# Other tick lags in the last layers, and the embedding matmul in two halves in the first attention

### What does this kernel compute?

```python
# first attention (block 0)
h = einsum('bld,ed->ble', patches, W_tok) + b_tok
q, k, v = split(h @ qkv_w.T)                       # 16 heads of 16
q, k = layernorm_per_head(q), layernorm_per_head(k)
k = k - k.mean(over tokens)
h = layernorm(h + softmax(q k' / 4) v @ proj_w.T + proj_b)
xn = rms_norm(h) * norm_scale;  scores = xn @ w_router    # routing of the next layer
...
# last feed-forward of block 2, after perm (one-hot of the routing) is known
sel   = einsum('btd,btes->besd', grouped, perm)
inner = relu(einsum('besd,esdf->besf', sel, f1) + bias)
inter = einsum('besf,esfd->besd', inner, f2)
h = layernorm(h + einsum('besd,btes->btd', inter, perm))
# attention of block 3
lam = sigmoid(h @ W + b)
s_t = lam_t * s_(t-1) + (1 - lam_t) * h_t          # per image, over 64 tokens
h = layernorm(h + s)
# feed-forward of block 3
x_scale = max|h| / 127                              # over all tokens
x_int8 = clip(round(h / x_scale), -128, 127)
h = layernorm(h + (x_int8 @ w_int8.T) * x_scale * w_scale + bias)
```

### Which lines change?

In the first attention the embedding is issued in two halves: the first three chunks of tile t + 1 between `values` and `turn_p`, the last three at the head of the tick. The turn of the normed row stands ahead of `queries_keys`, and its copy on ScalarE ahead of `squares`. In the last layers `mote_bias` and `own` are loaded first, with waits of their own; the first tile of `back` is fetched in two parts. The gate and scan ticks have other lags. The scan works on segments of 65 columns with a zero ahead of each image, and adds x(t-1) - x(t), made on GpSimd, ahead of the product with lam; the product with (1 - lam) and the clearing of a column on VectorE are gone. The turn back is now eight matmul records against the identity instead of two transposes. In the int8 ticks the clamp on GpSimd is gone, VectorE writes bf16 itself, GpSimd makes the third norm, and the lags are other ones.

```diff
@@ -461,14 +461,24 @@
 
             @block.tensor
             def _(pe):
-                def embed(t):
+                def embed(t, chunks):
+                    for c in chunks:
+                        ins = pe.matmul(X, patches[t % SLOTS_IN][:, c, :], w_tok[:, c, :], start=(c == 0),
+                                        stop=(c == PC - 1), skip_group_check=True)
+                    return ins
+
+                def first_half(t):
                     pe.wait_ge(sem(f"patches{t % SLOTS_IN}"), 16 * (t // SLOTS_IN) + 16)
                     if t >= 4:
                         pe.wait_ge(sem("xnT_copied"), t - 3)
-                    for c in range(PC):
-                        ins = pe.matmul(X, patches[t % SLOTS_IN][:, c, :], w_tok[:, c, :], start=(c == 0),
-                                        stop=(c == PC - 1))
-                    ins.then_inc(sem("embedded"), 1)
+                    embed(t, range(0, PC // 2))
+
+                def next_half(t):
+                    if t + 1 < T:
+                        first_half(t + 1)
+
+                def second_half(t):
+                    embed(t, range(PC // 2, PC)).then_inc(sem("embedded"), 1)
...
                 def turn_xn(t):
                     pe.wait_ge(sem("xn_made"), t + 1)
+                    pe.wait_ge(sem("hT_copied"), min(t + 4, T))
                     transposes(pe, halves(XNT), xn_all[:, t, :], ident[:, :], DC).then_inc(sem("xnT_made"), 1)
...
-                ticks([(0, embed), (2, turn_out), (0, turn_h), (2, project), (1, scores), (0, queries_keys), (0, values),
-                       (3, turn_xn), (1, turn_p), (0, turn_qk), (3, route_scores), (1, attend)])
+                first_half(0)
+                ticks([(0, second_half), (2, turn_out), (0, turn_h), (2, project), (1, scores), (3, turn_xn),
+                       (0, queries_keys), (0, values), (0, next_half), (1, turn_p), (0, turn_qk), (3, route_scores),
+                       (1, attend)])
...
-                ticks([(2, copy_oT), (0, copy_hT), (0, squares), (1, exponent), (0, head_guess), (0, copy_v), (3, copy_xnT),
+                ticks([(2, copy_oT), (0, copy_hT), (3, copy_xnT), (0, squares), (1, exponent), (0, head_guess), (0, copy_v),
...
-        xT = [sb(f"xT_e{p}", [P, DC, P]) for p in range(2)]
-        lam = [sb(f"lam{p}", [P, DC, P]) for p in range(2)]
-        ug = sb("ug", [P, DC, P])
-        y = [sb(f"y{p}", [P, DC * P]) for p in range(2)]
+        xT = [sb(f"xT_e{p}", [P, DC, 2, TOK + 1]) for p in range(2)]
+        lam = [sb(f"lam{p}", [P, DC, 2, TOK + 1]) for p in range(2)]
+        y = [sb(f"y{p}", [P, DC, 2, TOK + 1]) for p in range(2)]
...
-        weights = [(mote_bias, "mote_bias"), (own, "own_tok"), (w_lam, "lam_w"), (b_lam, "lam_b"), (w8, "int8_w"),
-                   (w_scale, "int8_scale"), (bias, "int8_b")]
+        weights = [(w_lam, "lam_w"), (b_lam, "lam_b"), (w8, "int8_w"), (w_scale, "int8_scale"), (bias, "int8_b")]
+        SPLIT = 12
...
+                sp.dma_start(mote_bias[:], io["mote_bias"]).then_inc(sem("mote_bias"), 16)
+                sp.dma_start(own[:], io["own_tok"]).then_inc(sem("own"), 16)
...
+                def first_back(quads):
+                    for p in range(3):
+                        sp.wait_ge(sem(f"stored{p}"), 16 * len(range(p, quads.stop, 3)))
+                    at = slice(4 * quads.start, 4 * quads.stop)
+                    for g in range(2):
+                        sp.dma_start(back[0][g * ME + at.start:g * ME + at.stop, :, :], inter[0:GPT, at, :]
+                                     .rearrange("(k g) e d -> g e k d", g=2)[g]).then_inc(sem("back0"), 16)
+
                 for q in range(QUADS):
                     sp.wait_ge(sem("res_low"), q + 1)
                     sp.wait_ge(sem("res_high"), q + 1)
                     sp.dma_start(inter[:, 4 * q:4 * q + 4, :], res[q % 3][:, :, :]).then_inc(sem(f"stored{q % 3}"), 16)
-                for p in range(3):
-                    sp.wait_ge(sem(f"stored{p}"), 16 * len(range(p, QUADS, 3)))
-                for t in range(T):
+                    if q == QUADS - 2:
+                        first_back(range(0, SPLIT))
+                first_back(range(SPLIT, QUADS))
+                for t in range(1, T):
...
                 def turn_y(t):
                     pe.wait_ge(sem("scanned"), t + 1)
                     if t >= 2:
                         pe.wait_ge(sem("added2"), t - 1)
-                    transposes(pe, halves(scanned_bank(t)), y[t % 2], ident[:, :], DC).then_inc(sem("y_turned"), 1)
+                    for c in range(DC):
+                        for i in range(2):
+                            ins = pe.matmul(scanned_bank(t)[i * TOK:(i + 1) * TOK, c * P:(c + 1) * P],
+                                            y[t % 2][:, c, i, 1:TOK + 1], ident[:, :], start=True, stop=True,
+                                            skip_group_check=True)
+                    ins.then_inc(sem("y_turned"), 1)
...
-                mix_back(0)
-                ticks([(2, turn_y), (0, turn_x), (0, one_ahead(mix_back)), (0, lam_logits)], 2)
+                ticks([(0, mix_back), (4, turn_y), (2, lam_logits), (1, turn_x)], 4)
                 pe.wait_ge(sem("row_top"), 1)
                 pe.transpose(banks[:, 2, 0:P], top[:, 0:1].to_broadcast([P, P]), ident[:, :]).then_inc(sem("tops"), 1)
                 pe.wait_ge(sem("w_ready"), 1)
-                ticks([(0, turn_q), (1, turn_v), (0, int_sums)], 1)
+                ticks([(0, turn_q), (2, turn_v), (1, int_sums)], 2)
...
-                act.wait_ge(sem("weights"), 16 * len(weights))
+                act.wait_ge(sem("mote_bias"), 16)
                 relu(0)
                 for q in range(QUADS):
                     if q + 1 < QUADS:
                         relu(q + 1)
                     copy_high(q)
+                act.wait_ge(sem("weights"), 16 * len(weights))
                 act.copy(w[:, :, :], w8[:, :, :].bitcast(I8)).then_inc(sem("w_ready"), 1)
-                ticks([(0, first_norm), (0, copy_xT), (2, second_norm), (0, gate)], 2)
+                ticks([(1, first_norm), (2, gate), (1, copy_xT), (5, second_norm)], 5)
                 act.wait_ge(sem("scaled"), 1)
-                ticks([(0, copy_qT), (0, dequantize), (2, third_norm)], 2)
+                ticks([(0, copy_qT), (1, dequantize)], 1)
...
-                def clamp(t):
-                    pool.wait_ge(sem("q_low"), t + 1)
+                def steps_of_x(t):
+                    pool.wait_ge(sem("xT_copied"), t + 1)
                     if t >= 2:
-                        pool.wait_ge(sem("qT_made"), t - 1)
-                    pool.tensor_scalar(qb[t % 2][:, :], qf[t % 2][:, :], -128.0, None, ALU.max
-                                       ).then_inc(sem("q_ready"), 1)
-
-                pool.wait_ge(sem("weights"), 16 * len(weights))
+                        pool.wait_ge(sem("y_turned"), t - 1)
+                    x_now = segments(xT[t % 2])
+                    pool.tensor_tensor(segments(y[t % 2])[:, :, 1:TOK + 1], x_now[:, :, 0:TOK], x_now[:, :, 1:TOK + 1],
+                                       ALU.subtract).then_inc(sem("stepped"), 1)
+
+                def third_norm(t):
+                    root(3, t)
+                    if t >= 2:
+                        pool.wait_ge(sem(f"out{t % 2}"), 16 * (t // 2))
+                    pool.tensor_scalar(res_q[t % 2][:, :], r3[t % 2][:, :], agg[3][t % 2][:, 0:1],
+                                       agg[3][t % 2][:, 1:2], ALU.subtract, ALU.mult).then_inc(sem("ln3_done"), 1)
+
+                for b in (*xT, *lam, *y):
+                    pool.memset(segments(b)[:, :, 0], 0.0).then_inc(sem("padded"), 1)
+                pool.wait_ge(sem("padded"), 6)
+                pool.wait_ge(sem("own"), 16)
                 for t in range(T):
                     pool.tensor_tensor(perm_t[:, t, :], perm_t[:, t, :], own[:, :], ALU.mult).then_inc(sem("owned"), 1)
-                ticks([(0, rstd(1)), (2, rstd(2))], 2)
-                ticks([(0, clamp), (2, rstd(3))], 2)
+                ticks([(0, rstd(1)), (1, steps_of_x), (4, rstd(2))], 4)
+                ticks([(0, third_norm)], 0)
...
-                    dve.tensor_tensor(r2[t % 2][:, :], x[t % 4][:, :], scanned_bank(t), ALU.subtract
-                                      ).then_inc(sem("added2"), 1)
+                    dve.scalar_tensor_tensor(out=r2[t % 2][:, :], in0=x[t % 4][:, :], scalar=2.0, in1=scanned_bank(t),
+                                             op0=ALU.mult, op1=ALU.add).then_inc(sem("added2"), 1)
                     statistics(2, r2, t)
 
                 def scan(t):
                     dve.wait_ge(sem("lam"), t + 1)
-                    dve.wait_ge(sem("xT_copied"), t + 1)
-                    dve.scalar_tensor_tensor(out=flat(ug), in0=flat(lam[t % 2]), scalar=1.0, in1=flat(xT[t % 2]),
-                                             op0=ALU.subtract, op1=ALU.mult).then_inc(sem("ug"), 1)
```

(70 more changed lines are left out.)

### What does the profiler show before the change?

One profiled execution on the slowest core, in us unless ns is written; L12 is line 12 of the kernel. 1 busy time (PEld: TensorE's weight loads), 2 busy tenths in 40 slices (PEclk: granted clock), 3 DMA queues, 4 the chain that ended last, 5 costly groups with the idle time before them and its releaser, 6 DMA issues. The chain is left out here.

```text
span 1481.0 us, 23865 instructions
## 1 busy us (share of the span) xinstructions
PE 1168.3 (79%) x8627; PEld 853.3 (58%) x8627; DVE 843.6 (57%) x2014; ACT 572.1 (39%) x1356; POOL 553.3 (37%) x620
## 2 busy tenths in 40 slices
PE   4888886598999999676767777774899998686756
PEld 3666664487988989532334444342777776464432
DVE  2566565511212122556999999994577776324776
ACT  1444442111111211154566666661344444233436
POOL 0111111232332323333899999991112111011336
PEclk9999996699999999898898999995999999776565
DMA  3111100688888887386000000002000040055301
GB/s 128 32 38 44 44 9 15 231 331 334 306 314 303 320 304 265 103 214 163 0 0 1 1 1 1 1 1 78 8 12 8 12 172 2 1 214 183 113 15 58
DMA packets 83300, 162.18 MB, mean 110 GB/s; under 512 B 44080, under 2 KB 62128, under 8 KB 77168
## 3 DMA queue, kind: packets, MB, share of 16 engines
q1 hardware_dynamic: 55488, 111.23, 21.7%
q0 software_dynamic: 10512, 45.10, 8.3%
q10 hardware_dynamic: 17184, 4.33, 1.3%
HBM read 134.28 MB, written 26.35 MB: 108 GB/s over the span
## 5 line engine op out<-in xcount | busy, mean ns | idle before, releaser
L1398 PE MATMUL banks<-made,ident 128*128 128x512 f32 x256 | 152.4, 681 | 90.8 <-DVE made L1609 90.3
L895 PE MATMUL banks<-rowsT,w_up 128*128 128x128 f32 x1716 | 202.2, 278 | 0.1
L895 PEld LDWEIGHTS banks<-rowsT,w_up 128*128 128x128 f32 x1716 | 198.9, 195 | 0.7 <-DMA w_up<-in_up_w 0.4
L1661 POOL TENSOR_TENSOR ys<-xT_d,q_by_time 128x1024 f32<-128x1024 f32 x63 | 148.7, 2361 | 19.3 <-ACT xT_d L1481 9.8
L1504 ACT ACTIVATE banks<-banks,rate 128x256 f32<-128x256 f32 x256 | 104.1, 445 | 116.4 <-DVE made L1600 116.4
L1398 PEld LDWEIGHTS banks<-made,ident 128*128 128x128 f32 x256 | 41.7, 203 | 154.7 <-ACT banks L1504 129.9
L1665 POOL TENSOR_TENSOR ys<-ys 128x512 f32<-128x512 f32 x126 | 124.8, 990 | 9.9
L910 PE MATMUL banks<-w_down,hT 128*128 128x256 f32 x468 | 115.1, 388 | 0.6 <-DVE res L1079 0.6
L1069 DVE TENSOR_TENSOR hT<-banks,silu 64x128 f32<-64x128 f32 x39 | 11.0, 283 | 173.0 <-ACT silu L953 173.0
L839 POOL DMA_DIRECT2D w_down<-in_down_w x39 | 22.8, 584 | 197.6 <-PE banks L910 192.5
L910 PEld LDWEIGHTS banks<-w_down,hT 128*128 128x128 f32 x468 | 82.6, 189 | 22.0 <-issue 13.9
(11 more groups left out here) (315 smaller groups left out, 2388.4 us busy)
## 6 DMA issues: line engine op xcount, KB each, us to landing
w_up<-in_up_w SPq DMA_DIRECT2D x39, 1408.0 KB, 5.9
w_down<-in_down_w POOLq DMA_DIRECT2D x39, 768.0 KB, 4.9
inter<-res_x SPq DMA_DIRECT2D x16, 512.0 KB, 2.6
back<-inter SPq DMA_DIRECT2D x16, 512.0 KB, 3.7
patches<-in_patches SPq DMA_DIRECT2D x16, 384.0 KB, 3.1
f<-in_f SPq DMA_DIRECT2D x6, 1024.0 KB, 10.6
ys<-token_rows SPq DMA_DIRECT2D x16, 256.0 KB, 2.8
xn_rows<-xn_all SPq DMA_DIRECT2D x16, 128.0 KB, 1.7
```

What stands on the lines that cost most here:

```text
L895: ins = pe.matmul(out[:, m * P:(m + 1) * P], w[:, c, m * P:(m + 1) * P], x[:, c, :], start=(c == 0), stop=(c == 1))
L1398: pe.matmul(S[(t + 1) % 2][:, halves[h], :, :], ident[:, :], outer[:, halves[h], :, :], start=False, stop=True, skip_group_check=True).the ...
L1661: pool.tensor_tensor(qs[:, :, :, :], Sc[(t + 1) % 2][:, :, :, :], bcast(qt[:, t, :, :], 2, HD), ALU.mult).then_inc(sem("qs_made"), 1)
```

### How long did it take before?

| what | value |
|---|---|
| median of 3 executions | 1481.62 us (1480.22 to 1492.69) |
| the profiled execution | 1482.68 us, span 1481.0 us |
| TensorE / VectorE / ScalarE / GpSimd busy | 79% / 57% / 39% / 37% of the span |

### What happened to the run time?

Change in run time: -3.3%.

The changed kernel takes 1433.78 us (median of 4 executions, 1430.67 to 1436.44) beside 1480.92 us for the kernel before (now with a fourth execution): a ratio of 0.9665, with a 95% interval of 0.9619 to 0.9710. Its profiled execution took 1432.16 us, with a span of 1430.5 us. The forecast was 1445 us with a range of 1434 to 1461 us.

The account below looks back on a forecast made before the run. TensorE was taken to bound the first attention; VectorE's work fell to 3.8 us in gate and scan ticks, with TensorE's clock deciding. Savings of 15 + 6.5 + 11 + 4, stated as 36 us, gave 1445 us, range 1434 to 1461.

Parts of the forecast that it names:

- this term: Gate and scan ticks: about 4.1 us per tick instead of 4.9, 11 us off after a longer fill and drain.
- A second size: Gate and scan, turn back on TensorE: 2.08 us at clock 0.50, 1.16 at full speed, where it took 0.63.
- The clock: Gate and scan: a TensorE without pauses gets the high clock; 3.4 us per tick there, 5.9 at the low one.
- The rival: Gate and scan: TensorE stays at 0.50, ticks 5.9 us, 16 us given back; kernel about 1487 us; no separate chance.
- The int8 step: Int8 ticks: clamp of 0.85 us leaves GpSimd, VectorE's 2.06 us replace 2.26; with the start, 4 us off.
- The first attention: First attention: 1.43 us leave the tick's head, less about 0.45 us new wait; 0.95 us per tick, 15 over 16 tiles.
- The experts: Experts: first activation about 6 us earlier with its own small load, split return perhaps half a microsecond; 6.5 us in sum.
- The half microsecond: Experts' end: the return fetched in two parts gives perhaps half a microsecond.
- The layers between: Layers between first attention and experts, no instruction changed: forecast difference 0 us.
- the forecast terms: Savings of 15 (first attention), 6.5 (experts), 11 (gate and scan) and 4 us (int8), summed there as 36 us.

### Why was the prediction right in its direction and wrong in its size?

**The main cause of the outcome is the gate and scan stage,** which fell from 86.7 to 60.8 us, 25.9 of the 50.5 us by which the two profiled executions differ. With the old lags put back, and the new arithmetic kept, the stage took 78.1 us; with the old arithmetic put back, and the new lags kept, 69.6 us. So the lags are worth 17.3 us there and the arithmetic 8.8 us.

**The step that failed was the size of this term.** It was forecast at 11 us, with a tick of 4.1 us: VectorE's work at 3.8 us, and some room for ticks in which TensorE runs at 1.2 GHz. The tick became 3.33 us, and TensorE had the full clock from the first scan to the last (1327.45 to 1372.44 us). VectorE's 3.8 us started from too high a base, 4.3 us before the change. With the old arithmetic behind the new lags, VectorE worked without a wait and took 3.92 us, and two ticks of the kernel before had taken 3.93 us. Without the product and the clear, 3.33 us are left; that saving, 0.59 us, was forecast nearly right at 0.5.

A second size was wrong, but did not set the tick, in which TensorE is busy for 2.5 of 3.33 us. The turn back was given the 1.16 us of the eight gate matmuls at the full clock, because it has as many records over as many columns; it took 0.66 us. The difference goes with the stationary side: 64 columns of weights (`128*64` in its row) against 128. Taking off 0.27 us for one matmul, the seven others follow each other at about 55 ns, (0.66 - 0.27) / 7, against 127 ns, (1.16 - 0.27) / 7. Sixteen records with 64 stationary columns in the first attention of the kernel before took 1.09 us, again 55 ns, (1.09 - 0.27) / 15, so the price could be read ahead of the run. The Trainium skill, page "TensorE: Matmul & The Clock Gate", section "LDWEIGHTS (loading the stationary operand)", says that a weight load takes its time by the number of its columns; the trace agrees, with 0.42 us for eight loads of 64 columns and 0.97 us for eight of 128.

**The clock came out as hoped, for a reason that holds only in part.** The forecast took it that a TensorE without pauses would get the high clock. The granted clock in the stage rose from 0.62 to 0.89, and it was also 0.85 with the new arithmetic alone and 0.79 with the new lags alone. In the changed kernel it rose as the forecast has it: TensorE was busy without a pause from 1323.0 to 1327.4 us, at 0.50 up to 1325.7 us and at 0.99 behind it. But from the first scan to the last TensorE did pause, busy for 34.82 of 44.99 us, and kept 1.00. With the old arithmetic behind the new lags it paused more, for 1.80 us at a time and busy for 2.12 of 3.91 us in a tick at 1.00, and twice in the stage the clock fell back to 0.50. How many pauses it may have, no run shows, so that the clock held to the end is partly luck. What it was worth can be said in part. With the new lags and the old arithmetic a tick took 3.91 us at 0.50 as at 1.00, so there the low clock cost nothing; in the kernel before, ticks took 4.6 to 5.9 us at 0.50 and 3.93 us in the two whole ticks at 1.00. Its share of the 25.9 us stays open, since those two ticks stand singly between longer ones. The rival, a TensorE that stays at 1.2 GHz with ticks of 5.9 us, did not occur.

**The int8 step failed in its sign.** 4 us were forecast as a gain, and the stage became 6.3 us longer, 46.2 to 52.5. The forecast compared the work of the engines (VectorE's 2.06 us for a tick of 2.26) and missed the order in which two steps wait for each other. TensorE's turn of the result of tile t - 2 was put behind its turn of the quantized rows of tile t. VectorE's addition needs the first, and the next quantized rows come after that addition: a closed loop of 2.80 us, in which no engine is busy all the time. With only these two turns exchanged, the tick fell to 2.23 us and the stage to 45.4 us. GpSimd's new norm (1.23 us, where the clamp took 0.85) was not the cause. Even so the stage gave only 0.8 us against the kernel before: VectorE's own work did not bound the tick, since it still waited 0.35 us for the turn.

**The first attention was right in its mechanism and close in size.** 0.95 us per tick was forecast, from 1.43 us of embedding that leave the head of the tick less a new wait of 0.45 us; the tick fell by 1.06 us (13.63 to 12.57), the new wait is 0.28 us, and another grew from 0.30 to 0.42 us, so that 1.43 - 0.40 = 1.03 us of it are accounted for. The stage gave 17.1 us, where 15 were said.

**The experts were right in their sum, by terms that missed.** Loading the first activation's bias by itself was forecast to give 6 us and the return in two parts half a microsecond. The first activation followed the first matmul by 2.1 us instead of 9.1, which gives 7.0. The half microsecond did not come: between the last expert matmul and the first mix TensorE stood idle for 7.81 us before (from 1340.27 us) and 8.94 us after (from 1308.20 us). The last store was issued 0.76 us after that matmul before, and 1.64 us after it in the changed kernel (1309.84 us), behind 1.23 us of issues for the first part of the return. The stage became 6.7 us shorter in all. That is read from the two traces and was not tried apart.

**What no instruction changed moved as well, and the misses partly cancelled.** The layers between, given 0, were 7.1 us shorter in the first trace. In the six other profiled kernels, the changed one run again among them, the same instructions took 1033.3 to 1046.8 us, with 1037.0 before. Against the forecast the gate and scan stage gave 14.9 us more, the layers between 7.1, the first attention 2.1 and the experts 0.2, and the int8 stage 10.3 less: 14.0 us in sum, near the difference between the 50.5 us of the traces and the forecast terms (15 + 6.5 + 11 + 4 are 36.5, not 36). So it is partly luck that the total came as near as it did, and luck of the run on which side of the range's end it fell: the changed kernel took 1433.78 us in one comparison, 0.2 us outside, and 1441.25 us in another, inside. These are 47.1 and 42.4 us under the kernel before, and the stretches that were changed add up to 43.4 us.

### What carries over to other kernels?

When the lags of a staged loop are changed, write down for each engine which step stands behind which, and follow the waits round until they close: the length of that loop is the tick, whatever the sums of busy time say. Here one pair in the wrong order cost 7.1 us in a stage of 52.5, while new lags elsewhere gave 17.3 us with the same arithmetic.

Read the cost of a small matmul from a row with the same number of stationary columns, not only the same number of records. And before two whole kernels are compared by a few microseconds, cut both traces at the same instructions: what no one changed may have moved by as much.

### What did the runs show of the hardware that was not expected?

- The same 5,800 or so matmul records of the middle layers, in the same order, took TensorE 840.4 us in one execution and 858.2 us in another, and the stretch 1029.9 and 1046.8 us, with a granted clock of 0.93 and 0.91.
- The last stages repeated closely beside that: in three traces with the changed last layers the gate and scan stage took 60.8 us each time and the int8 stage 52.5 or 52.6 us, the latter at a granted clock of 0.50.
- With the new lags and the old arithmetic, a gate and scan tick took 3.91 us at a granted clock of 0.50 and of 1.00, with TensorE busy for 3.26 us of it in the one and 2.12 us in the other.
- On GpSimd, the pass over 128x256 with two operands per partition took 1.23 us, the clamp with one constant 0.85 us, and the difference of two such arrays 0.61 us.
